# Indexed gathers and scatters by GpSimd's transfers in a top-k attention, and key tiles in pairs

**Profiler page.** How to read it: one execution, slowest core, us unless ns; L and a number is a source line. 1 busy time by engine, 2 the same in 40 slices (tenths; PEclk the granted TensorE clock), 3 DMA queues, 4 the chain that set the end, 5 groups by cost and what they waited for, 6 DMA issues and landing times.

```text
span 1259.2 us, 29903 instructions
## 1 busy us (share of the span) xinstructions
PE 934.9 (74%) x10052; PEld 482.9 (38%) x10052; DVE 968.2 (77%) x2634; ACT 673.9 (54%) x1261; POOL 372.0 (30%) x366
## 2 busy tenths in 40 slices
PE   0406767577675766758788879988889888899894
PEld 0203434243342433425453434444444443444342
DVE  7487999579995799958887778877668676688891
ACT  0443434844248443485644567656746566566673
POOL 2616940429404393134540015001320016000000
PEclk9998777687676876869878989999989999899996
DMA  1102112021120212113141212331141311412110
GB/s 34 50 28 76 43 53 98 30 94 50 63 80 30 99 51 79 57 36 130 58 155 53 85 35 70 112 110 33 42 146 36 121 35 35 148 57 69 36 52 18
DMA packets 50720, 84.64 MB, mean 67 GB/s; under 512 B 8049, under 2 KB 21376, under 8 KB 50560
## 3 DMA queue, kind: packets, MB, share of 16 engines
q1 hardware_dynamic: 50560, 82.60, 19.8%
HBM read 42.76 MB, written 26.87 MB: 55 GB/s over the span
## 4 chain that ended last, share of the span: by engine, by line
PE 40%; DVE 29%; issue 12%; ACT 9%; DMA 4%; SPq 3%; POOL 1%; DVEq 0%; ACTq 0%; POOLq 0%
PE vbank L1357 10%; PE sbank L1345 9%; PE mbank L1327 9%; DVE mx_halves L1055 5%; ACT q_slots L824 4%; PE ybank L1266 3%; DVE max_sb L1051 3%; PE xbank L1290 3%; DVE sel_t L1040 3%; DMA queries<-g_row 2%; DVE sel L1031 2%; ACT probs L775 2%; DVE cmp L983 1%; DVE stats L1111 1%; PE ybank L1433 1%
## 5 line engine op out<-in xcount | busy, mean ns | idle before, releaser
L775 ACT ACTIVATE probs<-sbank 128x512 f32<-128x512 f32 (+1 forms) x768 | 409.0, 569 | 287.2 <-PE sbank L1345 285.0
L1055 DVE TENSOR_REDUCE mx_halves<-mbank 128x1 f32<-128x512 f32 (+1 forms) x640 | 410.6, 683 | 124.4 <-PE mbank L1327 119.6
L1345 PE MATMUL sbank<-queries,keys 128*128 128x512 bf16 (+1 forms) x768 | 265.3, 396 | 81.1 <-ACT probs L775 55.7
L1327 PE MATMUL mbank<-keys,queries 128*128 128x512 bf16 (+1 forms) x768 | 266.8, 426 | 49.9 <-DVE mx_halves L1055 46.4
L1357 PE MATMUL vbank<-probs,values 128*32 128x128 f32 (+1 forms) x6144 | 279.7, 288 | 6.5 <-ACT pv_sb L797 5.9
L724 POOL TENSOR_SCALAR sel<-iota_u,pos_col 128x204 bf16<-128x204 bf16 x240 | 197.6, 841 | 274.4 <-DVE pos_col L1021 143.4
L1357 PEld LDWEIGHTS vbank<-probs,values 128*32 128x32 f32 x6144 | 143.5, 113 | 191.9 <-issue 145.1
L731 POOL TENSOR_TENSOR var<-mv,eps_t 128x8 f32<-128x8 f32 x12 | 2.4, 200 | 502.3 <-DVE mv L1115 502.3
L1327 PEld LDWEIGHTS mbank<-keys,queries 128*128 128x128 bf16 (+1 forms) x768 | 78.0, 114 | 150.2 <-DVE mx_halves L1055 74.0
L1345 PEld LDWEIGHTS sbank<-queries,keys 128*128 128x128 bf16 x768 | 69.1, 104 | 154.3 <-ACT probs L775 94.6
L1051 DVE TENSOR_SCALAR_CACHE_REDUCE max_sb<-max_sb 102x512 bf16<-102x512 bf16 x128 | 82.7, 679 | 55.7 <-ACT max_sb L791 55.5
(11 more groups left out here) (146 smaller groups left out, 962.6 us busy)
## 6 DMA issues: line engine op xcount, KB each, us to landing
pos_b<-positions SPq DMA_DIRECT2D x32, 408.0 KB
k_parts<-k_part SPq DMA_DIRECT2D x48, 256.0 KB, 3.0
keys<-k_parts SPq DMA_DIRECT2D x64, 192.0 KB, 2.5
values<-v_all SPq DMA_DIRECT2D x32, 256.0 KB, 2.8
q_parts<-q_part SPq DMA_DIRECT2D x24, 256.0 KB, 2.6
queries<-q_parts SPq DMA_DIRECT2D x32, 192.0 KB, 3.0
values<-v_all SPq DMA_DIRECT2D x32, 128.0 KB, 2.8
attention<-att SPq DMA_DIRECT2D x7, 512.0 KB, 3.3
```

The costliest lines, as they stand in the source:

```text
L775: act.activation(probs[:, kt % RING, 0:L.nq], sbank[kt % 2][:, 0:L.nq], ACT.Exp, scale=L.scale).then_inc(exp_done, 1)
L1055: dve.tensor_reduce(to, mbank[(2 * q + c) % M_BANKS][0:L.qw, :], AX_X, ALU.max).then_inc(max_red, 1)
L1327: pe.matmul(mbank[(2 * q + c) % M_BANKS][0:L.qw, :], queries[:, s, c0:c0 + L.qw], keys[:, s, c * 512:c * 512 + 512], start=True, stop=True ...
L1345: pe.matmul(sbank[kt % 2][:, 0:L.nq], keys[:, s, kt * P:kt * P + P], queries[:, s, q0:q0 + L.nq], start=True, stop=True).then_inc(score_mm, 1)
```

**Old kernel.**

| what | us |
|---|---|
| measured time, median of 3 (1255.84 to 1259.53) | 1259.49 |
| the profiled execution: its own time / the span of its trace | 1260.89 / 1259.2 |
| PE / DVE / ACT / POOL busy in the span | 934.9 / 968.2 / 673.9 / 372.0 |
| first attention: the sel_t tiles' matmuls run from / to | 143.4 / 696.3 |
| ACT: q_slots spreads (L824) / copied maxima (L791), busy | 82.7 / 71.1 |
| PE: gather matmuls (L1290), busy | 76.0 |
| DVE in 220 to 346 us, seven units: o_part (L1094, L1096, L1097, L1098) and att (L1106, L1107), busy | 6.2 + 4.9 |
| DVE maxima: from PSUM (L1055) / from ScalarE's copy (L1051), mean ns | 683 / 679 |

**Task.**

```python
Q, K, V = proj(Wq, bq), proj(Wk, bk), proj(Wv, bv)        # (B*16, 1024, 8)
_, top_idx = top_k(norm(Q, axis=2), 1024 // 5)            # 204 queries of each head
Q_sel = take_along_axis(Q, top_idx[:, :, None], axis=1)
attn = softmax(einsum('bud,bld->bul', Q_sel, K) * 8 ** -0.5)
out_sel = einsum('bul,bld->bud', attn, V)
out_full = zeros((B * 16, 1024, 8)).at[arange(B * 16)[:, None], top_idx].set(out_sel)
x = layernorm(x + merge_heads(out_full) @ Wo.T + bo)
x = layernorm(x + ffn(x))      # ffn: layernorm, a dense attention of 8 heads, and + x once more
```

**Modification.** The ranks of a head's chosen queries are turned into a table of token numbers: the rank is cut in a high digit (13 values) and a low one (16), one-hots of both are multiplied on TensorE with the token's row and column numbers, the diagonal blocks are picked and summed on VectorE, and two transfers and a TensorE turn lay the table out with a rank on each partition. GpSimd then gathers the rows of 8 values of a unit's queries from DRAM by four indirect transfers, cuts them in bf16 parts itself and writes them in slots; TensorE only turns them. Outputs of a unit are scattered to DRAM by four more indirect transfers, into rows that zeros were stored to at the start. The one-hot tiles, the matmuls that used them, the parts of the outputs and the spreads on ScalarE are gone; all maxima are reduced by VectorE from PSUM. On TensorE the key tiles of the first attention are taken in pairs (two scores, then a maximum's matmuls, then two values), as in the second. The steps of preparing have another order: q alone first, then k, and three new steps (digits, index, table) at slots 19, 20 and 22.

```diff
-K_SLOTS = (0, 1, 0, 1, 2, 0)
-Q_SLOTS = (0, 0, 1, 1, 0, 2)
+K_SLOTS = (0, 1, 2, 0, 1, 0)
+Q_SLOTS = (0, 0, 0, 1, 1, 2)
...
+HI, LO = 13, 16
+RANKS = HI * LO
+
+
+BLOCK = 144
...
+PREPARE = ([(1, "q", 0), (1, "q", 1), (2, "squares", 0), (2, "norm", 0), (3, "norm", 1), (3, "upper", 0)]
+           + [(5, "k", 0), (6, "k", 1)]
+           + [(4 + r, "round", r) for r in range(ROUNDS)]
+           + [(15, "positions", 0), (16, "positions", 1), (17, "positions", 2), (17, "positions", 3)]
+           + [(17, "v", 0), (18, "v", 1), (18, "position", 0), (19, "digits", 0), (20, "index", 0), (22, "table", 0)])
+
+PREPARE_FIRST = [({"v": 6}.get(step, slot), step, i) for slot, step, i in PREPARE]
...
+            def store_q1(seg):
+                held(y_read, seg.y("q", 1) + 1)
+                if seg.layer is not None:
+                    for i in range(2):
+                        held(rows_in[i], gathered(seg.batch, 6 + i))
+                sp.dma_start(q1_dram[0], q32[:, :]).then_inc(q1_out, 16)
+
+            def turn_ranks(seg):
+                held(idx_rdy, seg.other + 1)
+                for g in range(2):
+                    sp.dma_start(ranks[8 * g:8 * g + 8, :].rearrange("p (a l) -> p a l", l=LO), rank_row[:, g, :]).then_inc(ranks_in, 16)
...
+            def low_rows(seg):
+
+                pool.wait_ge(lo_rdy, seg.other + 1)
+                pool.tensor_tensor(lo_row[:, :, 1], lo1[:, :, :].rearrange("p (t h) l -> p t h l", t=TT),
+                                   iota_x[:, :].rearrange("p (t h o) -> p t h o", t=TT, o=1).broadcast_to([P, TT, H1, LO]),
+                                   ALU.mult).then_inc(lox_rdy, 1)
+
+            def gather_rows(seg, u):
+
+                _, b, v = seg.unit(u)
+                if v == 0:
+                    pool.wait_ge(q1_out, b * 16 + 16)
+                    pool.wait_ge(y_read, seg.y("table", 0) + 1)
+                pool.sem_inc(p_hold, 1)
+                for i in range(QTS):
+                    h = 2 * v + i // 2
+                    at = bass.IndirectOffsetOnAxis(idx_g[:, i % 2, h:h + 1], 0)
+                    pool.indirect_dma_start(q_sel[:, v % 2, i, :], None, token_rows(q1_dram), at).then_inc(rows_in[v % 2], 16)
+
+            def slot_rows(seg, u):
+
+                _, b, v = seg.unit(u)
+                n = b * 24 + v * 3
                 slot_read(pool, seg, u)
+                pool.wait_ge(rows_in[v % 2], gathered(b, v))
+                to = q_slots[:, v % 2, 0:(QTS - 1) * BLOCK + 48]
+                block = bass.AP(to.tensor, to.offset, [list(to.ap[0]), [BLOCK, QTS], [SLOTS, HD1], [1, SLOTS]])
+                frm = q_sel[:, v % 2].rearrange("p i (d o) -> p i d o", o=1)
+                rest_q = q_rest[:, :, :].rearrange("p i (d o) -> p i d o", o=1)
+                ones = ones_t[0:HALF, 0:QTS * HD1 * 3].rearrange("p (i d o) -> p i d o", i=QTS, d=HD1)
+                pool.tensor_tensor(block[:, :, :, 0:3], frm.broadcast_to([HALF, QTS, HD1, 3]), ones, ALU.mult).then_inc(s_step, 1)
+                pool.wait_ge(s_step, n + 1)
+                pool.tensor_tensor(rest_q, frm, block[:, :, :, 0:1], ALU.subtract).then_inc(s_step, 1)
+                pool.wait_ge(s_step, n + 2)
+                pool.tensor_tensor(block[:, :, :, 3:5], rest_q.broadcast_to([HALF, QTS, HD1, 2]), ones[:, :, :, 0:2],
+                                   ALU.mult).then_inc(s_step, 1)
+                pool.wait_ge(s_step, n + 3)
+                pool.tensor_tensor(block[:, :, :, 5:6], rest_q, block[:, :, :, 3:4], ALU.subtract).then_inc(qs_rdy, 1)
+
+            def scatter_indices(seg):
+
+                pool.tensor_scalar(idx_s[:, :, :], idx_f[:, :, :], batch_row[0:HALF, 0:1], None, ALU.add).then_inc(idxs_rdy, 1)
+                pool.wait_ge(idxs_rdy, seg.batch + 1)
                 pool.sem_inc(p_hold, 1)
-                for i in range(dve_tiles(v), 16):
-                    h, t = i // TT, i % TT
-                    ins = pool.tensor_scalar(sel[:, v % 2, h, t, :], iota_u[:, :], pos_col[:, t, 2 * v + h:2 * v + h + 1],
-                                             None, ALU.is_equal)
-                ins.then_inc(sel_p, 1)
+                pool.tensor_scalar(batch_row[:, :], batch_row[:, :], float(P * TT * H1), None, ALU.add).then_inc(b_next, 1)
+                pool.wait_ge(b_next, seg.batch + 1)
+
+            def scatter_rows(seg, u):
+
+                pool.wait_ge(x_read, seg.x("turn", u) + 1)
+                pool.sem_inc(p_hold, 1)
+                for i in range(QTS):
+                    h = 2 * u + i // 2
+                    at = bass.IndirectOffsetOnAxis(idx_s[:, i % 2, h:h + 1], 0)
+                    pool.indirect_dma_start(token_rows(att1_dram), at, o_sel[:, u % 2, i, :], None).then_inc(rows_out[u % 2], 16)
...
+                    scatter_indices(seg)
                     for u in range(L1.units):
-                        if seg.prepare and u == 1:
-                            split_q(seg)
                         if seg.prepare and u == 2:
                             split_k(seg)
+                        if seg.prepare and u == 5:
+                            low_rows(seg)
                         if seg.layer_of(u + 3) is L1:
-                            sel_tiles(seg, u + 3)
+                            gather_rows(seg, u + 3)
+                            slot_rows(seg, u + 3)
                         if seg.between and u in (1, 2):
                             deviations(norm_no(seg, u - 1))
-                    if seg.between:
-                        split_q2(seg)
+                        if u:
+                            scatter_rows(seg, u - 1)
+                        if seg.between and u == 4:
+                            split_q2(seg)
+                    scatter_rows(seg, L1.units - 1)
+                    for i in range(2):
+                        pool.wait_ge(rows_out[i], scattered(seg.batch, 6 + i))
...
-            def copy_maxima(seg, u, q):
...
-                if name == "spread":
...
-                        if L.one and kt == 0 and seg.layer_of(u + 1) is L1:
-                            copy_maxima(seg, u + 1, 3)
-                        if L.one and kt in (2, 4, 6) and seg.layer_of(u + AHEAD) is L1 and copied(L, kt // 2 - 1):
-                            copy_maxima(seg, u + AHEAD, kt // 2 - 1)
                         if kt == 1 and u:
                             copy_values(seg, u - 1)
-                        if kt == 0 and ("gather", u + AHEAD) in seg.index:
+                        if kt == 1 and ("gather", u + AHEAD) in seg.index:
...
-            def build_sel(seg, u):
-
-                v = seg.unit(u)[2]
-                slot_read(dve, seg, u)
-                for i in range(dve_tiles(v)):
-                    h, t = i // TT, i % TT
-                    ins = dve.tensor_scalar(sel[:, v % 2, h, t, :], iota_u[:, :], pos_col[:, t, 2 * v + h:2 * v + h + 1],
-                                            None, ALU.is_equal)
-                ins.then_inc(sel_v, 1)
-
-            def build_sel_t(seg, u):
-
-                dve.wait_ge(pb_in[u % 2], seg.batch * 64 + 16 * (u // 2 + 1))
-                for h in range(2):
-                    for half in range(2):
-                        ins = dve.tensor_scalar(sel_t[:, u % 2, h, half, :], pos_b[:, u % 2, h, :],
-                                                iota_p[0:HALF, half:half + 1], None, ALU.is_equal)
-                ins.then_inc(selt_v, 1)
+            def digits(seg):
+
+                flat = pos_i[:, :, :].rearrange("p t h -> p (t h)")
+                own(seg, dve.tensor_scalar(dig_i[:, 0, :], flat, 4, None, ALU.logical_shift_right))
+                own(seg, dve.tensor_scalar(dig_i[:, 1, :], flat, LO - 1, None, ALU.bitwise_and))
+                own(seg, dve.tensor_copy(dig[:, :, :], dig_i[:, :, :]))
+
+                def one_hot(i, n):
+                    shape = [P, TT * H1, n]
+                    return (dig[:, i, :].rearrange("p (x o) -> p x o", o=1).broadcast_to(shape),
+                            iota_x[:, 0:n].rearrange("p (o l) -> p o l", o=1).broadcast_to(shape), ALU.is_equal)
+
+                dve.tensor_tensor(lo1[:, :, :], *one_hot(1, LO)).then_inc(lo_rdy, 1)
+                dve.wait_ge(lo_rdy, seg.other + 1)
+                dve.tensor_scalar(lo_row[:, :, 0].rearrange("p t h l -> p t (h l)"),
+                                  lo1[:, :, :].rearrange("p (t h) l -> p t (h l)", t=TT), row_p[:, 0:1], None, ALU.mult)
+                dve.tensor_tensor(hi1[:, :, :], *one_hot(0, HI)).then_inc(hi_rdy, 1)
+
+            def indices(seg):
+
+                dve.wait_ge(y_mm, seg.y("index", 0) + 1)
+                dve.tensor_tensor(picked[:, :].rearrange("p (a m) -> p a m", a=4),
+                                  ybank[0:8 * HI, :].rearrange("p (a m) -> p a m", a=4),
+                                  diagonal[:, :, :].rearrange("p (o k) l -> p o (k l)", o=1).broadcast_to([8 * HI, 4, 8 * LO]),
+                                  ALU.mult).then_inc(y_read, 1)
```

(139 more changed lines are left out.)

199 lines of the change are left out of this document (91 added, 108 removed).

**Forecast.** VectorE was taken to pace the first attention: 139 us net saved there, less 20 at the start and 18 in three loop batches, gives 101 us off, 1159 us. The stated forecast was 1162 us, between 1110 and 1222.

**Outcome.** The kernel now needs 1.4% more time.

The changed kernel takes 1278.57 us, the median of four runs (1275.77 to 1279.02), against 1259.51 us before: a ratio of 1.0142, 95% interval 1.0099 to 1.0184. It is slower by 1.4%, which is small but lies clear of the interval.

What follows compares the result with a forecast made beforehand.

Steps and rivals of the forecast that it cites:

- The saving on VectorE: First attention: selection tiles 67.9, turned selections 61.1, output splitting and summing about 50 us leave VectorE; net 139 us less.
- The term of new work: New VectorE work for digits, one-hots and the index table, estimated at 10 us a batch, 40 in all.
- the 101 of the sum: Whole kernel: 139 us saved on VectorE, less 20 at the start and 18 in loop batches, leaves 101 us.
- The premise: First attention, about 100 to 700 us: VectorE sets the pace; savings on ScalarE and TensorE are largely off the path.
- The price of an issue: GpSimd's eight indirect transfers a unit, unpriced; each may take 1.2 us before GpSimd paces units of about 14 us.
- The start: Before the first maxima: new chain of digits, index matmuls, rank transfer, gathers and slot rows, estimated 20 us longer.
- The chain of the table in the loop: The start's chain, late in three loop batches with the next gather behind it: about 6 us each, 18 in all.
- The other side that was named: GpSimd issues over 2 us make 20 us a unit, 640 for 600, kernel 1310 us; chance of slower 0.08.
- the main sum of 1159: Whole kernel: the time forecast after taking off 139 - 20 - 18 = 101 us.
- the break-even: First attention loop: with waits and slot rows some 4 us a unit, GpSimd keeps pace up to 1.2 us an issue.
- The rivals: First attention, from the experiments: paired key tiles, all maxima through three banks, or lower clock set the pace; no chance given.

**Why the prediction was wrong.**

It forecast 1162 us (1110 to 1222) for a change that takes 1278.57 us where the kernel before takes 1259.51.

**The main cause.** In the first attention GpSimd became the engine that all wait for. It gets eight indirect transfers a unit, each of which holds it 1.08 to 1.14 us with 0.30 us to the next; with the wait for the gathered rows and the slot rows a unit takes 14.4 to 14.8 us of its queue where nothing else stands in it, and the work that comes once a batch stands in the same queue. With only one gather and one scatter left of four each, and everything else as changed, the kernel took 1148.41 us, 130.2 us less. With one useless gather more in each unit it took 1313.39 us, 34.8 us more. With the scatters issued while the gathers were landing, the same work took 1249.14 us, 29.4 us less. (The kernel before took 1262.77 us beside these three and 1259.51 beside the changed kernel; by the ratios the differences are 133, 31.9 and 30.4 us.)

**The saving on VectorE: right in size, wrong in where it counts.** The prediction took 139 us net off VectorE's work, and its busy time fell by 136.9 us, from 968.2 to 831.3. The term of new work was estimated at 10 us a batch; in a loop batch of the trace it is some 7.7 us (2.29, 0.75 and 1.9 us for the three wide ones, 0.69 and 1.02 us for picking and summing, the rest small). The failed step is the next one, which took this off the time. It holds only while VectorE sets the pace; after the change VectorE's maxima of the first attention waited 172.5 us for TensorE, and TensorE's turn of the queries 122.9 us for GpSimd. Where GpSimd was relieved, with one gather and one scatter of four, the kernel took 114.4 us less than the kernel before, near the 101 of the sum. That run also leaves out three quarters of the transfers, so it supports the size of the saving and does not prove it.

The premise itself was too strong. In the kernel before, VectorE's maxima waited 55.5 us for ScalarE's copies, and of that kernel's chain of waits in 150 to 690 us ScalarE's spreads were 8.3% and the gather matmuls 6.2%, so the work of ScalarE and TensorE was not off the path. No run prices it apart.

**The price of an issue: near the bound, and the bound was too high.** The prediction let GpSimd keep up with units of 14 us as long as an issue took 1.2 us, and gave it some 4 us a unit for waits and slot rows. These are 3.6 us in the unit of 14.84, and the engine is held 1.14 us by an issue on the mean; but the next issue comes only after 1.41 us. And the sum left out what else stands in the same queue once a batch: splitting the keys (2.36 + 2.13 + 2.36 + 2.13 = 9.0 us), the low digits' rows (3.64 us), and the wait until the next batch's table is there. From one batch's first work to the next it is 154.8 us (292.7 to 447.5), of which eight units at 14.84 us are 118.7. GpSimd's queue fills this batch from end to end: 72.7 us held by 64 issues, 22.2 between issues, 16.7 of waits for landings, 16.4 of slot rows, 9.0 of splitting keys, 3.6 of low digits' rows, 10.2 of waiting for the table and 3.6 at the batch's end make 154.4 us. The kernel before also needs about 155 us a batch (its ranks are ready at 216.3 + 1.2 and 526.8 + 1.2 us, two batches apart, 155.3 each). What VectorE gave up was thus used up whole by GpSimd in the steady batches.

**The last batch: where the loss lies.** The steady batches come out even; the last batch of the first attention takes 145.2 us for 117.4. The kernel before needs only 14.7 us a unit there, as no next batch is prepared beside it, so GpSimd's units of 14.4 to 14.8 us have no slack, and its work for the second layer comes on top. The forecast counted the same saving in all 32 units. Part of the loss is a hold-up in the changed kernel's timeline:

```profile
681.62 2.35 POOL L712 TENSOR_TENSOR q_part<-q,ones_t 128x1024 bf16<-128x1024 f32 x1
...
687.37 0.20 DVE L1133 COPY g_row<-xbank 8x102 bf16<-8x102 bf16 x1
...
690.90 3.23 SPq L612 DMA_DIRECT2D q_parts<-q_part  x6
...
698.72 1.43 SPq L525 DMA_DIRECT2D queries<-g_row  x2
...
701.81 0.86 PE L1386 MATMUL sbank<-queries,keys 128*128 128x408 bf16 x2 [13.11 <-DMA queries<-g_row]
```

GpSimd splits the second layer's queries from 681.6 us, behind its transfers; the kernel before starts this at 638.4. SyncE's queue of transfers holds the stores of these parts ahead of the next unit's guard rows, which VectorE has ready at 687.6. They are sent at 698.7, and TensorE stands idle for 13.1 us. What an earlier split would give back was not tried.

**The start: 20 us forecast, 15.2 measured** at the first exponential (113.0 to 128.2), near by two errors that cancel. By the marks that the prediction used, from the turning of the positions to the first maxima, the chain went from 13.4 us (89.2 to 102.6) to 38.2 (80.0 to 118.2): 24.8 us longer, not 20. But the positions are turned 9.2 us earlier, with the preparing steps in their new order, and the prediction had no term for that. The chain is digits, index matmuls, the picked ranks, the transfer, and then two units' gathers one after another. With one gather of four the first exponential came at 120.4 us, so 7.8 us of it are issues. Another 3.5 are one VectorE operation of 0.75 us, the rows of the low digits, which takes 4.23 us here beside GpSimd's operation on the same digits.

**The chain of the table in the loop: 6 us a batch forecast.** The changed kernel's chain of waits there shows what it is made of (start us, us, what):

```profile
226.15 3.65 POOL lo_row L738
229.89 3.61 PE ybank L1447 x16
233.52 0.70 DVE picked L1094
234.25 1.04 DVE rank_row L1099
235.38 0.74 SPq L589
236.17 1.91 DMA ranks<-rank_row
239.10 0.87 issue
239.98 1.15 POOL q_sel L752
```

GpSimd starts the low digits' rows at 226.15 us, when its scatters are out, ends them at 229.79, and can issue nothing until the table is there at 239.98: 10.2 us idle in each of three batches, 30.5 in all. The low digits' rows stand late because they queue behind the transfers, so this chain is longer for GpSimd's sake too.

**The other side that was named.** The prediction held that the change ends slower if an issue holds GpSimd over 2 us. It ended slower with 1.14 us, since the 0.30 us between issues, the work once a batch and the short units of the last batch were missing from that bound. Its own sum slipped too: 640 us in place of 600 gives 1300 us and not 1310, and the 3 us between the main sum of 1159 and the forecast of 1162 have no term. A chance of 0.08 for it was too low: GpSimd had no row with a price for the new operation, and the break-even that the prediction worked out itself (1.2 us) lay close to the only duration that it had (841 ns for a tile).

**The rivals.** TensorE's pairs are not part of it: with key tiles one by one the kernel took 1277.91 us, 0.7 us from the changed one. The granted clock fell from 0.76 to 0.68 in 150 to 600 us, and where GpSimd was relieved it was 0.74 in 150 to 550 us. In 150 to 600 us a maximum's matmul on 102 queries took 514 ns on the mean, where the kernel before took 483. The clock fell while TensorE did less in the same time (264.0 us busy for 307.9) and came back in most part when GpSimd was relieved, so it looks like a consequence. That it is not the cause is borne out by the run with key tiles one by one: its clock is 0.73 in 150 to 600 us, and its time is that of the changed kernel. A run at the same clock as before was not made.

**What to carry to other kernels.**

Before work is moved to an engine that looks half idle, lay out its queue for one unit of the loop in order: every issue with the gap behind it, every wait that it holds by itself, and the work that comes once a batch. If that sum is near the time of the unit, the saving elsewhere is bounded by it, whatever the busy shares say. Do it for every kind of stretch: here the batch with the shortest units lost 27.8 us, while the three others gained 13.4. And in a queue that must wait for its own transfers, put other issues between a transfer and what needs it: here that alone was worth 29.4 us.

**What the runs showed of the hardware.**

An indirect transfer of 102 rows of 32 bytes has a steady price on GpSimd (gathers 1098 ns at the least, 1107 in the median; scatters 1076 and 1082), and a gather's rows land 2.5 us after the issue in the median. The Trainium skill, DMA: Bandwidth & Descriptors, Anatomy of one DMA — SWDGE (gpsimd) path, puts the fixed cost of a transfer from this queue at about 2.0 us, mostly completion and not setup. The landing, counted from the start of the issue, is near it at 2.5 us; but here the setup, 1.1 us of the engine for each 102 rows, was on the path as well.

GpSimd and VectorE hold each other up in places. GpSimd's timeline and VectorE's in the changed kernel, the same 12 us:

```profile
217.60 1.69 POOL L789 DMA_INDIRECT attention<-o_sel,idx_scatter  x1 [0.58 <-issue]
219.59 2.57 POOL L789 DMA_INDIRECT attention<-o_sel,idx_scatter  x1 [0.30 <-issue]
222.47 2.27 POOL L789 DMA_INDIRECT attention<-o_sel,idx_scatter  x1 [0.31 <-issue]
225.04 1.08 POOL L789 DMA_INDIRECT attention<-o_sel,idx_scatter  x1 [0.30 <-issue]
226.15 3.64 POOL L738 TENSOR_TENSOR lo_row<-lo,iota_x 128x2048 bf16<-128x2048 bf16 x1
...
218.90 2.29 DVE L1085 TENSOR_TENSOR lo<-dig,iota_x 128x2048 bf16<-128x2048 bf16 x1
221.23 0.75 DVE L1087 TENSOR_SCALAR lo_row<-lo,row_p 128x2048 bf16<-128x2048 bf16 x1
221.90 1.88 DVE L1089 TENSOR_TENSOR hi<-dig,iota_x 128x1664 bf16<-128x1664 bf16 x1
...
225.42 4.41 DVE L1128 SCALAR_TENSOR_TENSOR g_part<-mx,g_part 102x4 bf16<-102x4 f32 x1
```

Scatters that else take 1.08 us take 1.69, 2.57 and 2.27 us beside VectorE's wide operations, and the fourth, beside no wide one, 1.08. In the whole trace 11 issues took over 1.5 us, and each of them ran beside a wide VectorE operation that reads two tiles in SBUF. Then a VectorE operation on 4 columns, 163 ns in the median, takes 4.41 us: it ends at 229.83, just behind GpSimd's lo_row at 229.79. The Trainium skill, SBUF — State Buffer, Who interferes with whom, says that a VectorE instruction with two SBUF inputs contends with a GpSimd instruction that reads SBUF, and that the lock is exclusive; the ends of these two agree with it. Over the whole span it is small: at 1082 and 1107 ns for each, 256 issues are 280.2 us, and they took 292.6.
